# Around the seam of block 0 and the local layers: last pair's divide on VectorE, masks in block 0's drain, second modulation among the first local items

## What was changed

The last pair of block 0 (`t == PAIRS - 1`) is divided by VectorE instead of GpSimd; VectorE waits for the transposes of pair 6 before it. The two masks and the bf16 identity are written in step 9 of block 0 instead of after the layernorm. The arithmetic of the second modulation (`mod_dve` with k = 1) stands behind `keys` of item 1 instead of before the first local item.

```diff
+        def masks(e):
+            e.wait_ge(s_co, 16 * 3)
+            e.wait_ge(s_mat[1], 16)
+            for j in range(2):
+                e.tensor_copy(MSKB[:, j, :].rearrange("p (u k) -> p u k", u=4),
+                              MSK[:, 1:2, 0:DH].broadcast_to([P, 4, DH])).then_inc(s_band, 1)
+            e.wait_ge(s_band, 2)
+            e.memset(MSKB[:, 0, 0:WIN], MASKED)
+            e.tensor_copy(IDB[:, :], IDN)
 # local_dve
+            def second_mod(n):
+                if n == 0:
+                    e.wait_ge(s_m, 4)
+                    mod_dve(e, chain, 1, 7, 0, 6)
-                (keys, 4, 1), (sums, 4, 0), (partners, 4, 2), (maxima, 4, 1),
+                (keys, 4, 1), (second_mod, 1, 0), (sums, 4, 0), (partners, 4, 2), (maxima, 4, 1),
 # block_dve, divide
-                if t >= PAIRS - BY_VECTOR:
+                if k == 0:
+                    if t == PAIRS - 1:
+                        p = t % 2
+                        e.wait_ge(g_w, FIRST + n + 1)
+                        e.wait_ge(g_tp, FIRST + n)
+                        e.tensor_tensor(pn[:, p, :].rearrange("p (g q) -> p g q", g=4),
+                                        pe_[:, p, :].rearrange("p (g q) -> p g q", g=4),
+                                        rs[:, p, 0:4].unsqueeze(2).broadcast_to([P, 4, S]), ALU.mult).then_inc(g_pn, 1)
+                elif t >= PAIRS - BY_VECTOR:
...
             def quantize(s):
+                if s == NS + 1:
+                    masks(e)
...
-            order = ([(residual, 7), (evac_pt, 3), (soft, 0), (weights, 1)],
+            order = ([(residual, 7), (evac_pt, 3), (soft, 0), (weights, 1), (divide, 1)],
 # block_pool, divide
+                if k == 0 and t == PAIRS - 1:
+                    return
 # vector engine's program
             ln_apply(e, 1, 0, 4, 3)
-            for j in range(2):
-                chain(e.tensor_copy(MSKB[:, j, :].rearrange("p (u k) -> p u k", u=4),
-                                    MSK[:, 1:2, 0:DH].broadcast_to([P, 4, DH])))
-            chain(e.memset(MSKB[:, 0, 0:WIN], MASKED))
-            e.tensor_copy(IDB[:, :], IDN)
-            e.wait_ge(s_m, 4)
-            mod_dve(e, chain, 1, 7, 0, 6)
-            local_dve(e)
+            local_dve(e, chain)
```

More of the change, by code:

```diff
@@ L238, in build @@
         g_dl = sem("g_dl")
+        s_band = sem("s_band")
         g_cp = sem("g_cp")
@@ L760, in local_act, with local_dve @@
                 (evac_early, magnitudes, half_square, half_deviation))
-        def local_dve(e):
+        def local_dve(e, chain):
             def partners(n):
```

## What the kernel has to compute

```python
mod = (silu(c) @ wmod)          # six vectors per layer: sa, ca, ga, sb, cb, gb; ga, gb kept away from 0
h = layernorm(x) * (1 + ca) + sa
x = x + ga * attn0(h)           # block 0: 16 heads, 256 tokens, softmax(q k^T / 0.04) v
h = layernorm(x) * (1 + cb) + sb
x = x + gb * local_layers(h)    # 6 layers: attention in windows of 32 tokens + a GELU network
mod = (silu(c1) @ wmod1)        # the second modulation
h = layernorm(x) * (1 + ca) + sa
x = x + ga * attn1(h)           # block 1
h = layernorm(x) * (1 + cb) + sb
x = x + gb * fp4_network(h)
```

## The kernel as it stood

| | |
|---|---|
| Time, median of 3 runs | 449.36 us |
| Profiled execution, its own time | 448.45 us |
| Its span on the slowest core (core 5) | 446.2 us |
| Busy: TensorE, VectorE, ScalarE, GpSimd | 87%, 71%, 69%, 49% of the span |
| Chain of waits that ended last | TensorE 56%, VectorE 20%, ScalarE 11%, issue 7% |
| Mean granted TensorE clock, core 5 | 0.985 |
| Granted clock 67 to 75 us, 75 to 87 us, 87 to 99 us | 1.00, 0.86, 1.00 |
| TensorE, VectorE busy in 67 to 75 us | 5.38 us, 7.21 us |

### Profiler output for the unedited kernel

How to read it: one execution, slowest core, us unless ns; L and a number is a source line. 1 busy time by engine, 2 the same in 40 slices (tenths; PEclk the granted TensorE clock), 3 DMA queues, 4 the chain that set the end, 5 groups by cost and what they waited for, 6 DMA issues and landing times.

```text
span 446.2 us, 18442 instructions; the slowest of 8 cores (439.5 to 446.2 us)
## 1 busy us (share of the span) xinstructions
PE 387.9 (87%) x7636; PEld 311.6 (70%) x7636; DVE 315.4 (71%) x851; ACT 309.2 (69%) x927; POOL 218.7 (49%) x241
## 2 busy tenths in 40 slices
PE   7869887799998989898989898989899887598786
PEld 6647566577776877777877787777777776465675
DVE  2679987567573776767676767676867685998396
ACT  2559842678885887878787878888888773465350
POOL 1063352677572839494848475755555100566010
PEclk9989999999996999999999999999999999999999
DMA  6992006000034000600051005100000000000000
GB/s 158 316 327 82 1 1 189 3 5 3 3 99 142 4 1 5 225 16 4 3 199 46 1 4 192 51 3 3 4 4 3 2 2 0 2 1 0 3 1 13
DMA packets 10479, 23.72 MB, mean 53 GB/s; under 512 B 1086, under 2 KB 8476, under 8 KB 9628
## 3 DMA queue, kind: packets, MB, share of 16 engines
q1 hardware_dynamic: 10396, 22.54, 16.0%
HBM read 22.40 MB, written 0.13 MB: 50 GB/s over the span
## 4 chain that ended last, share of the span: by engine, by line
PE 56%; DVE 20%; ACT 11%; issue 7%; SPq 2%; DMA 2%; POOL 1%; DVEq 0%; ACTq 0%; POOLq 0%
PE PS L461 10%; PE PS L481 5%; PE PS L551 5%; PE PS L493 4%; PE PS L538 4%; PE PS L514 3%; PE PS L1042 3%; PE PS L1031 3%; PE PS L498 3%; PE PS L576 2%; PE PS L1015 2%; DVE xg L846 2%; DMA MSK<-in_mask 2%; DVE rt L769 2%; ACT sq L647 2%
## 5 line engine op out<-in xcount | busy, mean ns | idle before, releaser
L681 ACT ACTIVATE SH<-PS,nb,rq 128x64 f32<-128x64 f32 x192 | 75.1, 396 | 17.8 <-DVE nb L805 17.6
L937 POOL TENSOR_TENSOR qk<-t,rt 128x512 f32<-128x512 f32 x48 | 61.1, 1273 | 34.4 <-DVE t L779 32.6
L928 POOL TENSOR_TENSOR rt<-rt,LT 128x512 f32<-128x512 f32 x48 | 61.3, 1277 | 25.4 <-DVE rt L769 25.1
L461 PE MATMUL PS<-XS,WL 128*128 128x128 f32 x384 | 55.8, 290 | 3.5 <-issue 2.0
L945 POOL TENSOR_TENSOR SH<-SH,rs 128x256 f32<-128x256 f32 x48 | 29.3, 611 | 55.8 <-DVE rs L814 55.6
L461 PEld LDWEIGHTS PS<-XS,WL 128*128 128x128 f32 x384 | 48.0, 196 | 10.3 <-issue 7.8
L790 DVE TENSOR_SCALAR rq<-rn 128x4 f32<-128x4 f32 x48 | 11.7, 244 | 38.8 <-ACT rn L669 38.8
L681 ACT ACTIVATION_READ_ACCUMULATOR SH<-PS,nb,rq 128x1 f32 x192 | 37.3, 194 | 0.0
L493 PE MATMUL PS<-sq,MAT 128*128 128x256 f32 x96 | 31.0, 405 | 7.0 <-ACT sq L647 6.4
L910 POOL TENSOR_SCALAR LT<-TAB,CO 128x256 f32<-128x256 f32 x24 | 26.6, 1112 | 20.1 <-DMA MSK<-in_mask 20.1
L647 ACT ACTIVATE sq<-PS 128x512 f32<-128x512 f32 x48 | 28.6, 596 | 10.8 <-DVE rt L769 10.2
(11 more groups left out here) (193 smaller groups left out, 920.0 us busy)
## 6 DMA issues: line engine op xcount, KB each, us to landing
WL<-in_wl SPq DMA_DIRECT2D x6, 2048.0 KB, 9.4
WB<-in_w SPq DMA_DIRECT2D x8, 512.0 KB, 8.1
W<-in_f SPq DMA_DIRECT2D x6, 341.0 KB
WM<-in_wmod SPq DMA_DIRECT2D x2, 384.0 KB, 7.7
W<-in_f SPq DMA_DIRECT2D x6, 128.0 KB
TAB<-in_tabs SPq DMA_DIRECT2D x1, 512.0 KB, 7.9
WG<-in_wgu SPq DMA_DIRECT2D x2, 128.0 KB, 5.8
W<-in_f SPq DMA_DIRECT2D x6, 42.5 KB
```

What stands on the lines that cost most here:

```text
L461: m = e.matmul(PS[:, n % 2, i * HALF:(i + 1) * HALF], WL[:, l % 2, w:w + P], x, start=True, stop=True)
L681: x = e.activation(pe_[:, p, u * DH:(u + 1) * DH], PS[:, B_SCORE, u * DH:(u + 1) * DH], ACT.Exp, bias=nb[:, p, u:u + 1], scale=rq[:, n % 4 ...
L928: e.tensor_tensor(x, x, table, ALU.mult).then_inc(s_t2, 1)
L937: e.tensor_tensor(qk[:, p, :], t1[:, p, :], rt[:, p, :], ALU.add).then_inc(s_add, 1)
```

## Forecast, written ahead of the run

Around the seam one chain was taken to bound the kernel: last pair's divide, transposes, copies and residual, layernorm, then VectorE. 2.0 - 1.7 - 1.3 + 1.9 = +0.9 us gave 450.3 us, between 447.6 and 452.6.

## Measured

Change in run time: +0.71%.

| | before | changed |
|---|---|---|
| Time, median (8 runs each) | 448.94 us | 452.11 us |
| Ratio changed to before, 95% interval | | 1.0071, 1.0041 to 1.0102 |
| Spans of the profiled execution, all cores | 439.5 to 446.2 us | 443.3 to 449.1 us |
| Granted clock of 57 to 67 us, core by core | 1.00 on all eight | 0.85, 1.00, 1.00, 0.83, 1.00, 0.83, 0.83, 1.00 |
| Granted clock of 87 to 99 us | 1.00 on all eight | 0.72 to 0.86 |

The change costs 0.7%, about 3.2 us.

A forecast was written before the change was run, and what follows sets the result against it.

The forecast's parts named there:

- the sum: Whole kernel: drain 2.0, seam -1.7, clock -1.3 and modulation 1.9 make +0.9 us, so 450.3 us.
- Drain: End of block 0: VectorE's copy of pair 6 waits behind divide and two quantization operations; about 2.0 us longer.
- Seam: Between layernorm and first local item: without masks and modulation the shuffle can follow its projection, 1.68 us less.
- Clock given back at the seam: TensorE's projections at the seam: if the shorter gap keeps the clock up, an estimated 1.3 us back.
- Modulation among the first items: Behind the keys of item 1, ahead of item 2's shuffle: 1.9 us of delay expected, with little slack.
- the clock term of the sum: At the seam: 1.3 us estimated back if TensorE's shorter gap keeps the clock up.
- A fall in the drain: End of block 0, slow side: clock falls while TensorE idles from about 60.6 to 62.9; no size given.

## Afterwards

### Why the prediction missed most of the loss

The main cause: the change makes two new gaps on TensorE, 2.27 us in block 0's drain (from the last pair's reciprocal to the residual) and 2.73 us at the third local item (the local layers run over 48 items, each begun by VectorE with a shuffle), and the TensorE clock falls after them. Of the 3.6 us by which the changed kernel is behind at the shuffle of the ninth local item (61.53 against 57.90 us after block 0's last reciprocal, means of eight cores), 2.9 us went away when idle matmuls were put into these two gaps (58.60), with the order and the waits of all else unchanged. The kernel as a whole took 452.11 us with the change, 1.0071 (1.0041 to 1.0102) of the kernel before, and 449.77 us with the idle matmuls added, 0.9994 (0.9951 to 1.0037).

The prediction was 450.3 us, 0.9 us slower, most likely within 0.5%; measured are 452.11 us and 0.71% slower. The time lies just inside its range (447.6 to 452.6), but the measured loss, 3.2 us, is three and a half times the forecast, and it held a loss over 0.5% for less likely (0.22) than one within 0.5% (0.65). That the time is inside the range is in part luck: the larger part of what the sum left out came from a fall of the clock that the prediction did not name.

- Drain, "about 2.0 us longer" because VectorE's copy out of PSUM for pair 6, the pair before the last, now stands behind the divide and two quantization operations: the mechanism held, at 1.88 us (7.85 to 9.73 us from reciprocal to residual). With the divide one step later, behind the copy, the residual came at 7.99 us. With the divide back on GpSimd it came at 7.86.
- Seam, from the layernorm's output to the first local item's shuffle, 1.68 us less when masks and modulation leave: 1.61 us measured (3.67 to 2.06).
- Clock given back at the seam, where a shorter gap on TensorE was to keep it up, 1.3 us: 1.51 us measured (6.04 to 4.53 between the first two shuffles).
- Modulation among the first items, 1.9 us of delay with little slack: 2.10 us measured where the clock stays up, that is with the idle matmuls (second to third shuffle 4.49 to 6.67, third to fourth 4.61 to 4.53).
- These four give 1.88 - 1.61 - 1.51 + 2.10 = 0.86 us, which is the 0.9 us that was predicted, and it is what every core of the kernel with idle matmuls in the gaps shows (ninth shuffle at 58.60, against about 57.75 on most cores of the kernel before).
- The step that failed is the clock term of the sum. It counted the fall that the shorter seam gives back, -1.3 us, and none that the new gaps bring. A fall in the drain was named only as a way to the slow side, without a time, and the fall behind the modulation was not named, although the sum itself put 1.9 us of new waiting there. Measured: third to fourth shuffle 5.9 to 7.0 us instead of 4.53 on all eight cores, 1.3 to 2.5 us; the drain 1.3 to 1.6 us more on four cores of eight. Averaged over the eight cores that is 2.2 and 0.7 us, together the 2.9 us. The old fall, behind a gap of 3.09 us at the seam in the trace of before, was traded for one new one on four cores and two on the other four.

The granted clock of the slow stretches bears this out: 0.63 of full speed on average from 85 to 93 us on one core, which mixes both levels of 1.2 and 2.4 GHz, and eight transposes that take 1.09 us at the upper level took 1.97 us. The Trainium skill, page "TensorE: Matmul & The Clock Gate", section "What's actually happening", says that the array has these two rates, chosen by how busy it has been lately, and that the watch on this runs freely and is not tied to the kernel's start. The trace fits both: the stretched and the unstretched durations are the two levels, and the same 2.27 us gap in the same execution was followed by a fall on four cores and by none on the other four.

Each of the two costly moves alone is nearly covered by what the shorter seam gives; together they are not. With the modulation put back ahead of the local layers the ratio to before is 1.0004 and the ninth shuffle 1.7 us behind, with the divide put back on GpSimd 0.9983 and 0.3 us behind, with both moves 1.0071 and 3.6 us behind.

What stays open: the kernel with the masks moved alone was not timed, so whether the two moves simply add up is not shown; nor was the changed kernel with the copy ahead of the divide and the modulation put back.

### What to carry to other kernels

When work moves to an engine that is idle on average, write down the queue of that engine at that place: here a divide that is 0.8 us faster (1.23 us on VectorE, 2.07 us on GpSimd) cost 1.9 us because one copy stood behind it, and moving it one step later took that to 0.14 us. And when a change shortens one gap on TensorE and opens others, price the clock at every gap, the new ones too: take the stretch of matmuls behind an old gap of similar length, and add what it lost to each new gap. Here the fall behind the old gap cost 1.51 us, and two more such falls on top of the 0.9 us of the sum make an estimate of 3.9 us, against 3.6 us measured at the ninth shuffle. Idle matmuls in the gap tested this and also removed the falls: 32 of them took 1.95 us and 38 took 2.30 us, inside gaps of 2.27 and 2.73 us.

### What the runs showed of the hardware that was not expected

- Gaps shorter than the 3.09 us of the kernel before are also followed by a fall of the clock: 2.73 us on all eight cores, in the changed kernel and in the one whose VectorE copies before it divides; 2.35 us at the same item on all eight, with the divide back on GpSimd; 2.27 us in the drain on four of eight in the changed kernel and on seven of eight in the one with the modulation put back. After 1.48 us at the first local item none of eight fell. The length of the last gap does not decide alone: with the modulation put back, the matmuls of the third item were stretched on three cores (0.94 to 1.22 us instead of 0.70), though the idle time just ahead of them was 0.95 us and the last gap above 2 us lay nine microseconds back.
- GpSimd's divide holds up VectorE's work between SBUF tiles: the two casts of the masks, begun 1.07 us into it, took 1.35 us and ended 0.35 us after it, against 0.48 us when VectorE divided, while VectorE's copy out of PSUM took 0.69 us beside it and 0.68 without it. The Trainium skill, page "SBUF — State Buffer", section "Terms", says that VectorE and GpSimd share a pair of SBUF ports which one of them holds for a whole instruction while the other is blocked; the casts agree with it. It cost nothing in the drain, which took 7.86 us with these casts in it and 7.85 us before.
